# The experts' down product: eight plain f32 products in place of twenty-four products of rounded and remainder parts

**Trace summary.** The page is one execution under the profiler, slowest core; times in us unless marked ns, Lnnn a source line. Parts: engine busy times, 40 slices in busy tenths (PEclk is TensorE's granted clock), DMA queues, the critical chain, the costliest instruction groups (busy, mean ns, idle before and its releaser), DMA issues.

```text
span 332.8 us, 6826 instructions
## 1 busy us (share of the span) xinstructions
PE 300.7 (90%) x2054; PEld 269.6 (81%) x2054; DVE 223.7 (67%) x478; ACT 171.4 (52%) x280; POOL 140.5 (42%) x192
## 2 busy tenths in 40 slices
PE   7996989999899989989886999999999999999940
PEld 5885768876787868866665899999999999999940
DVE  3277779576785767598695786776767676767620
ACT  1855347644448428452201475666755765567500
POOL 5440075212552046312115324656556656565641
PEclk9998999999999999999999799999999999999995
DMA  6943999420024100600005396577566765676131
GB/s 231 365 167 132 355 350 306 169 84 1 0 80 142 33 0 0 198 26 32 2 33 170 132 294 182 163 227 225 176 162 223 229 175 162 225 224 177 32 48 16
DMA packets 26192, 49.46 MB, mean 149 GB/s; under 512 B 1968, under 2 KB 17888, under 8 KB 26176
## 3 DMA queue, kind: packets, MB, share of 16 engines
q1 hardware_dynamic: 22192, 43.63, 39.0%
q0 software_dynamic: 3984, 5.64, 8.7%
HBM read 44.22 MB, written 5.04 MB: 148 GB/s over the span
## 4 chain that ended last, share of the span: by engine, by line
DMA 24%; issue 8%; PE 7%; DVE 7%; POOL 7%; POOLq 1%; DVEq 0%
DMA out<-xf,idx_out 23%; POOL idx_out L535 4%; PE bank L1077 4%; DMA xn<-xf_s,slot 2%; DVE spare L1256 1%; PE bank L910 1%; POOL out L556 1%; POOL xn L538 1%; DVE spare L1266 1%; POOL idx_in L535 1%; DVE x L1430 1%; DVE spare L1271 1%; DVE xf L1250 0%; PE bank L785 0%; DVE topi L1194 0%
## 5 line engine op out<-in xcount | busy, mean ns | idle before, releaser
L1077 PE MATMUL bank<-h,spare 128*128 128x128 f32 x640 | 76.3, 278 | 0.5 <-DVE h L1448 0.5
L1077 PEld LDWEIGHTS bank<-h,spare 128*128 128x128 f32 x640 | 74.6, 195 | 0.8 <-DVE h L1448 0.8
L785 PE MATMUL bank<-xhT,dense 128*128 128x256 f32 x272 | 61.1, 380 | 0.0
L1454 DVE TENSOR_TENSOR w_parts<-w2s,w_parts 128x1024 fp32r<-128x1024 f32 x40 | 47.3, 1221 | 15.3 <-ACT w_parts L738 15.3
L785 PEld LDWEIGHTS bank<-xhT,dense 128*128 128x128 f32 x272 | 50.9, 190 | 7.2 <-ACT spare L632 0.2
L1093 PE MATMUL bank<-w_parts,hs_hi 128*128 128x256 f32 (+1 forms) x160 | 46.9, 293 | 1.2 <-DVE xf L1515 1.2
L1095 PE MATMUL bank<-w_parts,hs_lo 128*128 128x256 f32 (+1 forms) x160 | 45.2, 282 | 0.0
L1094 PE MATMUL bank<-w_parts,hs_hi 128*128 128x256 f32 (+1 forms) x160 | 45.1, 282 | 0.0
L738 ACT CAST w_parts<-w2s 128x1024 fp32r x40 | 39.8, 1043 | 6.7 <-issue 6.7
L753 ACT CAST hs_hi<-xhT 128x512 fp32r<-128x512 f32 x40 | 24.8, 620 | 34.8 <-PE bank L1095 34.7
L1460 DVE TENSOR_TENSOR hs_lo<-xhT,hs_hi 128x512 fp32r<-128x512 f32 x40 | 27.7, 692 | 18.2 <-ACT hs_hi L753 18.0
(11 more groups left out here) (196 smaller groups left out, 463.8 us busy)
## 6 DMA issues: line engine op xcount, KB each, us to landing
spare<-in_w1T SPq DMA_DIRECT2D x19, 1024.0 KB, 5.0
w2s<-in_w2T SPq DMA_DIRECT2D x8, 1024.0 KB, 11.8
dense<-da_s SPq DMA_DIRECT2D x8, 512.0 KB, 4.5
spare<-q_s SPq DMA_DIRECT2D x4, 512.0 KB, 4.1
dense<-in_in_projT SPq DMA_DIRECT2D x1, 1160.0 KB, 6.6
dense<-in_up SPq DMA_DIRECT2D x1, 1024.0 KB, 8.8
dense<-in_down SPq DMA_DIRECT2D x1, 1024.0 KB, 11.5
out<-sh SPq DMA_DIRECT2D x4, 256.0 KB, 4.4
```

Of the source, the lines that this page charges most:

```text
L785: ins = pe.matmul(out_, l, r, start=(n == 0), stop=(n == len(pairs) - 1))
L1077: ins = pe.matmul(pH[par][n][:, j * P:(j + 1) * P], w1[par][:, k, f * P:(f + 1) * P], xT[:, par, k, :], start=(k == 0), stop=(k == KD - 1))
L1454: ve.tensor_tensor(w2_half(1 - par, 1, n), w2s[:, bass.ds(e, 1), at, :].rearrange("p e k d -> p (e k d)"), w2_half(1 - par, 0, n).bitcast( ...
```

**Old kernel.**

- Time, median of 3 runs: 335.09 us (334.78 to 335.91)
- The profiled execution: 334.71 us, span 332.8 us
- TensorE products busy: 300.7 us, 90% of the span
- VectorE busy: 223.7 us, 67%
- ScalarE busy: 171.4 us, 52%
- GpSimd busy: 140.5 us, 42%
- Down product, lines L1093 to L1095: 160 records each, means 293, 282 and 282 ns
- Hidden products, L1077: 640 records, mean 278 ns
- Rounding of W2, ScalarE L738: 40 times, mean 1043 ns
- Remainder of W2, VectorE L1454: 40 times, mean 1221 ns
- Rounding of the hidden values, ScalarE L753: 40 times, mean 620 ns
- Remainder of the hidden values, VectorE L1460: 40 times, mean 692 ns

**Reference program.**

```python
x = L0_attn_x                                   # (4, 256, 256) f32
xn = _layernorm(x, axis=-1)
...
def moe(x, gate_w, w1, w2):                     # 8 experts, w1 (8, 1024, 256), w2 (8, 256, 1024)
    logits = xf @ gate_w.T
    vals, idx = lax.top_k(logits, TOP_K)        # TOP_K = 2
    wts = jax.nn.softmax(vals, axis=-1)
    combine = jnp.sum(jax.nn.one_hot(idx, NUM_EXPERTS, dtype=x.dtype) * wts[..., None], axis=1)
    h = silu(jnp.einsum('td,efd->tef', xf, w1))
    eo = jnp.einsum('tef,edf->ted', h, w2)      # the down product
    out = jnp.einsum('ted,te->td', eo, combine)
...
h = h + x_moe
```

**Modification.** The rounded and remainder copies of W2 and of the hidden values are gone, with the instructions that make them and the semaphores between them. TensorE multiplies the f32 hidden values with W2 in its place in SBUF, eight products of 128x128 by 128x256 a tile; to find the expert it loads the expert's number into a register for each tile. All W2 must have landed before the first tile. Silu of a tile now waits until the down product before it has read the hidden values.

```diff
-            def round_w2(t, par, e, n):
-
-                at = slice(n * KH, (n + 1) * KH)
-                act.copy(w2_half(1 - par, 0, n), w2s[:, bass.ds(e, 1), at, :].rearrange("p e k d -> p (e k d)"))\
-                    .then_inc(s["w2_hi_ready"], 1)
-
             def hidden(t, par, n, first):
 
                 act.wait_ge(s["hid_ps"], 2 * t + n + 1)
                 if not first:
-                    act.wait_ge(s["hs_ready"], 2 * (t - 1) + n + 1)
+                    act.wait_ge((s["half_ps"], s["eo_ps"])[n], t)
                 act.activation(hs[:, n * 512:(n + 1) * 512], pH[par][n][:, :], ACT.Silu).then_inc(s["hid_ready"], 1)
-
-            def round_hs(t, n, first):
...
             def body(t, par, m):
-                e = expert_of(act, t)
-                if not (m is None and t == 1):
-                    act.wait_ge(s["eo_ps"], t - 1)
-                round_w2(t, par, e, 0)
-                round_w2(t, par, e, 1)
                 hidden(t, par, 0, False)
                 hidden(t, par, 1, False)
-                round_hs(t, 0, False)
-                round_hs(t, 1, False)
...
-            def down(t, q, first):
-
+            def down(t, first):
+
+                e = expert_of(pe, t)
                 if not first:
                     pe.wait_ge(s["eo_ready"], t)
                 for n in range(2):
-                    pe.wait_ge(s["hs_ready"], 2 * t + n + 1)
-                    pe.wait_ge(s["w2_ready"], 2 * t + n + 1)
+                    pe.wait_ge(s["hid_ready"], 2 * t + n + 1)
                     for j in range(KH):
                         f = n * KH + j
-                        h_hi, h_lo = [hs_parts[part][:, f * P:(f + 1) * P] for part in range(2)]
-                        w_hi, w_lo = [w2_parts[:, q, part, f, :] for part in range(2)]
-                        pe.matmul(pS[:, 0:D], h_hi, w_hi, start=(n == 0 and j == 0), stop=False)
-                        pe.matmul(pS[:, 0:D], h_hi, w_lo, start=False, stop=False)
-                        ins = pe.matmul(pS[:, 0:D], h_lo, w_hi, start=False, stop=(n == 1 and j == KH - 1))
+                        ins = pe.matmul(pS[:, 0:D], hs[:, f * P:(f + 1) * P], w2s[:, bass.ds(e, 1), f, :],
+                                        start=(f == 0), stop=(f == KF - 1))
                     ins.then_inc((s["half_ps"], s["eo_ps"])[n], 1)
 
+            pe.wait_ge(s["ld_w2"], 16 * NE)
             x_T(0, 0, 0, True)
...
             def body(t, par, m):
                 hidden(t, par, m + 2 - par)
                 x_T(t + 1, 1 - par, m + 1, False)
-                down(t - 1, par, False)
+                down(t - 1, False)
...
             def body(t, par, m):
-                e = expert_of(ve, t)
-                opening = m is None and t == 1
-                if opening:
-                    x_T(t + 1, 1 - par)
-                else:
-                    ve.wait_ge(s["eo_ps"], t - 1)
-                rest_of_w2(t, par, e, 0)
-                rest_of_w2(t, par, e, 1)
-                if not opening:
-                    x_T(t + 1, 1 - par)
-                rest_of_hs(t, 0)
+                x_T(t + 1, 1 - par)
                 weigh(t - 1, eo[1 - par], m is None)
-                rest_of_hs(t, 1)
```

More of the change, by code:

```diff
@@ L203, in split @@
             return nc.alloc_sbuf_tensor_at(name, shape, F32R, offset=address[over] + 4 * at)
-        w2_parts = split("w2_parts", [P, 2, 2, KF, D], "dense")
         free = 4 * KD * FF
@@ L217, in build @@
         hs = xhT[:, :]
[L218 to L224, removed]
+        KH = KF // 2
+        hs = xhT[:, :]
         eo = [xf[:, i, :] for i in range(2)]
@@ L255, in build @@
             wtab_ps wtab_ready xbc_ps xdt_ready xf_ready xf_stored xg_T xn_ready xnT_ps xnT_ready xres_ready xs_ready
-            hs_hi_ready hs_ready w2_hi_ready w2_ready xt_ps xT_ready y_ps yD_ready yf_ready z_ps zs_ready
+            xt_ps xT_ready y_ps yD_ready yf_ready z_ps zs_ready
         """
@@ L744, in hidden @@
                 if not first:
-                    act.wait_ge(s["hs_ready"], 2 * (t - 1) + n + 1)
+                    act.wait_ge((s["half_ps"], s["eo_ps"])[n], t)
                 act.activation(hs[:, n * 512:(n + 1) * 512], pH[par][n][:, :], ACT.Silu).then_inc(s["hid_ready"], 1)
-            def round_hs(t, n, first):
[L750 to L753, removed]
             act.wait_ge(s["tile_ready"], 1)
             copy_down(LASTB, 1)
-            e = expert_of(act, 0)
             hidden(0, 0, 0, True)
-            round_hs(0, 0, True)
-            act.wait_ge(s["ld_w2"], 16 * NE)
-            round_w2(0, 0, e, 0)
             hidden(0, 0, 1, True)
-            round_hs(0, 1, True)
-            round_w2(0, 0, e, 1)
             def body(t, par, m):
-                e = expert_of(act, t)
-                if not (m is None and t == 1):
-                    act.wait_ge(s["eo_ps"], t - 1)
-                round_w2(t, par, e, 0)
-                round_w2(t, par, e, 1)
                 hidden(t, par, 0, False)
                 hidden(t, par, 1, False)
-                round_hs(t, 0, False)
-                round_hs(t, 1, False)
             for t in (1, 2):
@@ L1104, in _ @@
             x_T(2, 0, 1, False)
-            down(0, 1, True)
+            down(0, True)
             hidden(2, 0, 2)
             x_T(3, 1, 1, False)
-            down(1, 0, False)
+            down(1, False)
             def body(t, par, m):
@@ L1112, in body @@
                 x_T(t + 1, 1 - par, m + 1, False)
-                down(t - 1, par, False)
+                down(t - 1, False)
             used = tiles_from_3(pe, body)
-            down(used - 1, bass.ds(used % 2, 1), False)
+            down(used - 1, False)
         @block.vector
@@ L1448, in x_T @@
                 ve.tensor_copy(xT[:, par].rearrange("p k t -> p (k t)"), tA[:, 0:KD * P]).then_inc(s["xT_ready"], 1)
[L1450 to L1462, removed]
             ve.wait_ge(s["ex_out"], 1)
@@ L1492, in _ @@
             ve.wait_ge(s["tile_ready"], 1)
-            e = expert_of(ve, 0)
             x_T(0, 0)
@@ L1504, in _ @@
                 .then_inc(s["wslot_ready"], 1)
[L1505 to L1508, removed]
             def weigh(t, rows_, first):
```

**Outcome.** Slower: a run takes 3.0% more time than it did.

The changed kernel takes 345.46 us (median of 4 runs, 345.12 to 345.62) beside 335.42 us of the kernel before in the same comparison: 10.0 us more, ratio 1.0299 with a 95% interval of 1.0277 to 1.0321. It is slower.

What follows compares the result with a forecast made beforehand. TensorE was taken to bound the loop over the experts' tiles. 335.1 us plus 9.7 for slower down products minus 2.6 at the end gave 342.2 us; the forecast was 342.3 us, between 339.5 and 346.5, with 0.94 for slower.

Steps and rivals of the forecast that it cites:

- TensorE bounds the loop, the rounding does not: Loop over the experts' tiles: TensorE has no idle time, 6.66 us a tile; removing rounding and subtractions frees engines nobody awaits.
- An f32 product is two records at 0.216 us each: Down product on TensorE: eight f32 products become sixteen 128x256 records 0.216 us apart, 3.46 us a tile.
- The way to a faster kernel: Down product: records as close as 128-column ones, 0.112 us, would take 1.8 us, kernel about 312 us; faster had 0.03.
- The rise by 0.51 us a tile: Down product on TensorE: 3.46 us instead of 2.95, so the period becomes about 7.17 us.
- 9.7 had been summed: Loop on TensorE: the longer period over the 19 down products ahead of the last one adds 9.7 us.
- A gain of 2.6 us at the end as the scatters catch up: Loop's end, GpSimd's scatters: their lag disappears, 5.7 us instead of 8.3 us after the 19th down product, -2.6 us.
- the two reasons given for it: GpSimd's scatter lag: 7.17 us a tile against about 6.5 needed, and index copies of 0.20 us instead of 0.99.
- The load of the expert's number on TensorE: New register load each tile on TensorE: if not hidden, up to half a microsecond a tile; only widens the range upward.

**Why the prediction was right in direction and in range, and 3 us short.**

The main cause of the slowdown is the price of the products on TensorE, which is busy without a gap through the loop over the experts' tiles. Eight plain f32 products of 256 columns are sixteen records that start 0.216 us apart, 3.46 us a tile; the twenty-four rounded ones started 0.1195 us apart, 2.87 us a tile. That is 0.59 us more a tile, and the period went from 6.66 to 7.25 us. Over the 18 periods from the first to the 19th down product the profiles differ by 10.52 us, and the whole time by 10.0 us. With only the products exchanged and all rounding work kept on ScalarE and VectorE, the kernel took 345.19 us; with the change as it is, 345.46 us; before, 335 us.

**TensorE bounds the loop, the rounding does not: right, and shown.** With the twenty-four rounded products kept and the rounding taken out of the loop, the period stayed at 6.66 us and the kernel took 333.71 us beside 335.02. So the relief of two engines by some 60 to 70 us of work each was worth about 1 us beside rounded products, and nothing that can be measured beside plain ones (345.46 us with it, 345.19 us without).

**An f32 product is two records at 0.216 us each, read from the stage that goes through the sequences: right.** The down product has the same x16 in 3.62 us as the products that the pace was read from. The way to a faster kernel, records 0.112 us apart as for 128 columns, did not come. With two of the three rounded products left, sixteen records as well, and the rounding made once, the down product took 1.99 us, the period was 5.69 us and the kernel took 317.82 us in one run: it is the kind of record that costs. The Trainium skill, in "FP8 and Floating Point Precision", section "TensorE Precision Notes", says that true FP32 takes four passes through the array. If a rounded product, one record, is one such pass, the trace agrees within some 10%: a plain product of 256 columns takes 2 x 0.216 = 0.43 us and a rounded one 0.12 us, a ratio of 3.6.

**The rise by 0.51 us a tile: mis-sized, it was 0.59 us.** The prediction compared 16 x 0.216 = 3.46 us with the 2.95 us between the first rounded record and the next hidden product. But the first rounded record behind the transposes took 0.20 us up to the second one, not 0.12, and the transposes ahead of it only 0.14 us instead of 0.22 us as in front of the plain products. In the trace of before this is seen as follows (TensorE's timeline):

```profile
253.65 0.38 PE L1059 MATMUL bank<-eye,xn 128*128 128x128 f32 x2
253.79 0.36 PE L1093 MATMUL bank<-w_parts,hs_hi 128*128 128x256 f32 x1
253.99 0.28 PE L1094 MATMUL bank<-w_parts,hs_hi 128*128 128x256 f32 x1
254.11 0.28 PE L1095 MATMUL bank<-w_parts,hs_lo 128*128 128x256 f32 x1
```

Hence 0.08 us of the 2.95 us belonged to the transposes' share, not to the rounded products. Counted from the start of the transposes, both stretches are whole: 3.09 us before (256.74 - 253.65) and 3.68 us after (263.24 - 259.56), and their difference is the 0.59 us. The 18 periods up to the 19th down product and the longer 19th product itself brought 10.52 + 0.51 = 11.0 us in the profiles, where 9.7 had been summed: 1.3 us too little. The trace of before had the better count: 24 records at the pace of the later ones, (256.62 - 253.99) / 22 = 0.1195 us, make 2.87 us.

**A gain of 2.6 us at the end as the scatters catch up: the lag went as foreseen, the size was off.** From the end of the 19th down product (the start of its last record and one pace more) to the issue of the last scatter there were 8.46 us before (325.14 - 316.68) and 6.88 us after (335.33 - 328.45), so 1.6 us came back. The 19th scatter was expected 1 us behind its product and came 1.85 us behind it: 0.39 us until VectorE begins to weigh, 0.48 us for that, and 0.98 us more until GpSimd's instruction starts. The last scatter came 5.03 us behind that one, not 4.7; the trace of before already had 4.95 us there (325.14 - 320.19). Of the two reasons given for it, more time per tile and shorter index copies, the time alone suffices: with plain products and the rounding kept, the copies still took 608 ns and the last scatter came 7.00 us after the end of the 19th down product. What makes the index copies short is shown: they fell from a mean of 753 ns to 182 ns once the rounding and VectorE's subtractions were gone, with nothing changed on GpSimd. That it is VectorE, and not ScalarE's rounding, is seen in the trace of before: each of the 16 copies that took 0.24 us or more ends 0.04 to 0.05 us after a subtraction ends. Two subtractions, one behind the other, and the copy that starts beside them:

```profile
259.29 2.36 DVE L1454 TENSOR_TENSOR w_parts<-w2s,w_parts 128x1024 fp32r<-128x1024 f32 x2 [0.95 <-ACT w_parts L738]
...
260.42 1.27 POOL L535 COPY idx_out<-slot 128x1 int32 x1 [1.14 <-DMA out<-xf,idx_out]
```

The second subtraction ends at 261.65 us and the copy at 261.69. So the copy seems not slowed but held until the subtraction is done. The Trainium skill has the rule for it in "GPSIMD Engine Reference", section "1. Specifications": GpSimd's SBUF interfaces are shared with VectorE, with contention when VectorE has two SBUF inputs, as each of these subtractions has. The trace agrees with it in the figures just given.

**The load of the expert's number on TensorE: rightly kept out of the sum.** Without it, every tile multiplying with the first expert's W2, the kernel took 345.48 us with a period of 7.24 us, as with it. The prediction set half a microsecond a tile beside the sum for it and named no row. The nearest is ScalarE's, which makes such a load in each tile of the kernel before: ahead of its first rounding of W2 it stood idle for 0.22 to 0.50 us in 16 of 17 tiles, with no wait that the trace shows.

**The rest of the 3 us.** The forecast was 342.3 us and the time 345.46 us. 0.3 us of that is the start: the sum began at 335.1 us, and the kernel before took 335.42 us beside the changed one. 1.3 us are the period's and 1.0 us the end's. The remaining half microsecond has no cause shown; in the two profiles it stands outside the loop, +0.74 us ahead of the first down product and +0.21 us behind the issue of the last scatter, of a difference of 10.4 us between the spans. Against what stands ahead of the prediction, the clock was not at full speed from the start of the loop. In the profiled execution of the kernel after, the opening of the loop, from the first transposes to the first down product, took 12.38 us instead of 10.71, as TensorE's clock was granted at its lower level for longer. Two stretches of 2 us, with PEclk as the third number from the end, first before and then after:

```profile
186.00:188.00 2.00, 2.00 (x16) 2.00 (x16) 1.09 (x5) 0.48 (x1) 0.72 (x1) 0.76 0.22 66
188.00:190.00 2.00, 2.00 (x30) 1.93 (x28) 1.69 (x3) 1.97 (x4) 0.18 (x1) 1.00 0.03 8
```

```profile
186.00:188.00 2.00, 2.00 (x11) 2.00 (x11) 1.46 (x4) 0.60 (x1) 0.44 (x1) 0.50 0.22 64
188.00:190.00 2.00, 2.00 (x16) 1.99 (x15) 0.66 (x1) 0.03 (x1) 0.00 (x0) 0.74 0.00 0
```

In both, TensorE had stood idle for 2.5 us, waiting for the first gathered rows, and soon after it went on the clock fell to 0.5, which is 1.2 GHz (0.50 from 184 to 186 us in both). But the longer stretch at the lower level is not what makes the changed kernel slower: in the other profiles with plain products the opening took 10.95 us (no load of the expert's number) and 11.0 us (rounding kept), close to the 10.71 of before, and these kernels took as long in all.

**What to carry to other kernels.**

Before splitting or unsplitting an f32 product, count records at their pace, not instructions: three rounded products of 256 columns (3 x 0.12 us) were cheaper here than one plain f32 product (2 x 0.216 us), and only TensorE's own sum counts while it is the engine without idle time. Work on other engines that fits under its period is nearly free, even 135 us of it over two engines; taking it away bought about 1 us, at the tail, while the products were rounded ones, and nothing once they were plain. When one stretch is exchanged for another, measure both from the last instruction that is the same to the next one that is the same; a cut at the first new instruction puts the cost of changing over in the wrong place, here 0.08 us in each of 19 tiles.

**What had not been expected of the hardware.**

- The first rounded record behind f32 transposes holds TensorE for 0.20 us instead of 0.12, but its start comes 0.14 us behind the start of the two transposes instead of 0.22 us; the change of kind shifts the boundary by 0.08 us and costs nothing as a sum (0.34 us to the second record, which is 0.22 + 0.12).
- A value loaded into a TensorE register in each tile, with the address of the moving operand made from it, cost nothing that can be measured: 345.48 us without it, 345.46 us with it, a gap of 0.22 us in both.
- VectorE's subtractions stretched GpSimd's copy of 128 integers ahead of a scatter from 182 to 753 ns on average, up to 1.27 us, and every stretched copy ends with a subtraction; the mean issue of a gather went from 1034 to 1190 ns. The index copy ahead of a gather is at 738 to 740 ns even without any subtraction (840 ns with them); what holds it there is open.
